# Attention and sign layer in fp32: first tile's scores taken ahead of the slots, TensorE given early transposes, the last three tiles' output spread over five PSUM banks

### What does this kernel compute?

```python
# x (8, 1024, 256) fp32, 16 heads of 16
def _local_mask(seq_len):
    i = jnp.arange(seq_len)[:, None]
    j = jnp.arange(seq_len)[None, :]
    return (j <= i) & (j >= i - 128)

h = layernorm(x)
q, k, v = (h @ W.T + b for each of Wq, Wk, Wv)
scores = jnp.einsum('bqhd,bkhd->bhqk', q, k) * 0.25
scores = jnp.where(mask, scores, -10000.0)
attn = softmax(scores) + 1e-09
ctx = jnp.einsum('bhqk,bkhd->bqhd', attn, v).reshape(B, S, 256)
x = x + ctx @ Wo.T + bo
x = x + jnp.einsum('bsi,oi->bso', layernorm(x), jnp.sign(weight))
```

### Which lines change?

Start. TensorE runs 28 transposes of the identity into a PSUM bank ahead of its first real one. The scores of tile 0, fills 0 to 3, and their exponentials are taken before the slots, between the three groups of maxima of tile 2, and are left out of slot 0. Tile 1's first group of maxima is put ahead of the transpose of tile 0's maxima. The negative maxima of tiles 0, 1 and 2 and the first pair's rows of ones are sent by DMAs from ScalarE's queue. GpSimd makes the second set of windows before the second pair's reciprocal root, and zeroes the second pair's columns of `q_stack` alone before those of pairs 2 and 3.

End. On TensorE, ScalarE, VectorE and GpSimd the four draining slots are replaced by written-out sequences in which tiles 5, 6 and 7 overlap: the transposed context sums use bank `gc`, the transposed context `gb`, the output projection `ga`, the transposed residual and the second layer the two `mx` banks. GpSimd masks the second half of the last tile's probabilities before the reciprocal root of tile 4. SyncE keeps the four draining slots.

```diff
--- before.py
+++ after.py
@@ -38,6 +38,8 @@
 MASKED = -1e30
 SUMS = 3 * DK + 1
 SC_FILLS = 8
+AHEAD = 4
+WARM = 28
 
...
         gb = bank("gb")
         gc = bank("gc")
...
@@ -227,10 +230,23 @@
             for b in range(BATCHES):
                 for t in range(TILES):
                     slot(b, t)
-            for t in range(4):
-                slot(BATCHES, t)
 
         block = ctx.enter_context(nc.Block())
+
+        def stack_ones(eng, i):
+            eng.wait_ge(ones_done, 1)
+            eng.wait_ge(k_zeroed, i + 1)
+            for c in range(C):
+                at = 64 * c + 3 * DK
+                eng.dma_start(k_stack[at:at + 1, HB * c:HB * (c + 1), 2 * P * i:2 * P * (i + 1)].bitcast(F32),
+                              ones[0:HB, :]).then_inc(ones_stacked[i], 16)
+
+        def stack_nmax(eng, b, t):
+            i, _ = halves(t)
+            eng.wait_ge(nm_done, TILES * b + t + 1)
+            at = 3 * DK
+            eng.dma_start(q_stack[at:at + 65:64, :, P * t:P * (t + 1)].bitcast(F32),
+                          nmax_t[:, i, :].bitcast(F32)).then_inc(nmax_stacked[i], 16)
 
         @block.sync
...
@@ -249,7 +265,7 @@
 
                 wait(sp, sc_filled, SC_FILLS * (TILES * (b - 1) + 2 * p + 2))
                 if g < PAIRS:
-                    sp.wait_ge(q_zeroed, 1 if g == 0 else 2)
...
@@ -304,8 +313,8 @@
                         stack_q(*part["k"], r)
                 if part["ks"]:
                     stack_k(*part["ks"])
-                if part["nm"]:
-                    stack_nmax(*part["nm"])
+                if part["nm"] and (b, t) != (0, 0):
+                    stack_nmax(sp, *part["nm"])
                 if part["load"]:
                     load_x(*part["load"])
...
@@ -333,18 +336,15 @@
             stack_q(0, 0, 1)
             set_k_max(0, 0)
             stack_q(0, 0, 2)
-            sp.wait_ge(ones_done, 1)
-            stack_ones(0)
             stack_k(0, 0)
             stack_q(0, 1, 0)
             set_k_max(0, 1)
-            stack_nmax(0, 0)
             stack_q(0, 1, 1)
-            stack_nmax(0, 1)
             stack_q(0, 1, 2)
             load_x(0, 3)
-            stack_ones(1)
             run(sp, slot)
+            for t in range(4):
+                slot(BATCHES, t)
             for i in range(2):
                 sp.wait_ge(y_stored[i], 16 * (NT // 2))
 
...
                 rows = slice(64 * rg, 64 * rg + QB)
                 pool.wait_ge(pool_setup, 3)
-                pool.wait_ge(nmr1_done, rg + 1)
+                if rg == 0:
+                    pool.wait_ge(nmr1_done, 1)
...
@@ -447,21 +450,30 @@
                     mask_probs(*now, 0)
                 if part["op"] and t == 3:
                     add_biases(*part["op"])
+                if (b, t) == (LAST, TILES - 1):
+                    mask_probs(b, t, 1)
                 if part["op"]:
                     rsqrt2(*part["op"])
 
             rsqrt1(0, 0)
             make_windows(0)
+            make_windows(1)
             rsqrt1(0, 1)
-            make_windows(1)
             g.memset(k_stack[:, :, 0:2 * P].bitcast(F32), 0.0).then_inc(k_zeroed, 1)
-            g.memset(q_stack[:, :, 2 * P:].bitcast(F32), 0.0).then_inc(q_zeroed, 1)
+            g.memset(q_stack[:, :, 2 * P:4 * P].bitcast(F32), 0.0).then_inc(q_zeroed, 1)
             rsqrt1(0, 2)
             g.memset(v_ones[:, :, :, DK:], 1.0).then_inc(memset_done, 1)
             sum_v(0, 0)
+            g.memset(q_stack[:, :, 4 * P:].bitcast(F32), 0.0).then_inc(q_zeroed, 1)
             g.memset(k_stack[:, :, 2 * P:].bitcast(F32), 0.0).then_inc(k_zeroed, 1)
             sum_v(0, 1)
             run(pool, slot)
+            add_biases(LAST, 5)
+            add_biases(LAST, 6)
+            rsqrt2(LAST, 5)
+            add_biases(LAST, 7)
+            rsqrt2(LAST, 6)
+            rsqrt2(LAST, 7)
 
         @block.scalar
...
@@ -533,8 +545,10 @@
                 a.activation(v_ones[:, 2 * p:2 * p + 2, :, 0:DK],
                              bank[:, :].rearrange("p (t h d) -> p t h d", t=2, h=H), ACT.Copy).then_inc(v_done, 1)
 
-            def exp(b, t, f):
-                n = TILES * b + t
+            def exp(b, t, f, ahead=False):
...
@@ -583,6 +597,8 @@
                 op, ff, k, pv = (part[n] for n in ("op", "ff", "k", "pv"))
                 if part["nm"]:
                     nmax_part(*part["nm"])
+                if (b, t) == (0, 0):
+                    stack_nmax(act, *part["nm"])
                 if now:
                     exp(b, t, 0)
...
             v_part(0, 0, ga)
             w_part("o")
+            stack_ones(act, 0)
             q_part(0, 1)
             k_part(0, 1, pv_bank)
             k_16_part(0, 1)
             nmax_part(0, 0)
-            v_part(0, 1, ga)
+            stack_nmax(act, 0, 0)
             norm1(0, 2)
             nmax_part(0, 1)
+            stack_nmax(act, 0, 1)
+            v_part(0, 1, ga)
+            exp(0, 0, 0, True)
+            exp(0, 0, 1, True)
             xt_part(0, 2, pv_bank)
+            exp(0, 0, 2, True)
+            exp(0, 0, 3, True)
             q_part(0, 2)
             v_part(0, 2, ga)
             run(act, slot)
+            second_hi(LAST, 4, late_t2)
+            first_hi(LAST, 5)
+            sums(LAST, 7)
+            first_hi(LAST, 6)
+            second_hi(LAST, 5, late_t2)
+            first_hi(LAST, 7)
+            second_hi(LAST, 6, late_t2)
+            second_hi(LAST, 7, late_t2)
 
         @block.vector
...
@@ -762,17 +793,17 @@
                 v.tensor_tensor(ct_lo[:, :, :], gb[:, 0:D].rearrange("p (c q) -> p c q", c=C),
                                 ct_hi[:, :, :].bitcast(F32), ALU.subtract).then_inc(ct_lo_done, 1)
 
-            def second_lo(b, t):
+            def second_lo(b, t, bank=gb):
...
@@ -890,20 +921,40 @@
             xt_part(0, 1, sc_bank[1])
             split_w(3, "o")
             stats1(0, 2)
-            for i in range(MXG):
-                row_max(0, 0, i, mx_turn(0, i))
+            for t in range(2):
+                for i in range(MXG):
+                    row_max(0, t, i, mx_turn(t, i))
             q_part(0, 1)
+            row_max(0, 2, 0)
             k_part(0, 1, pv_bank)
-            for i in range(MXG):
-                row_max(0, 1, i, mx_turn(1, i))
+            row_max(0, 2, 1)
             xt_part(0, 2, pv_bank)
-            for i in range(MXG):
-                row_max(0, 2, i, mx_turn(2, i))
+            row_max(0, 2, 2)
             q_part(0, 2)
             dve.wait_ge(b_loaded, 64)
             v.scalar_tensor_tensor(bvs[:, :], bv[:, :], ROWS * SPREAD, bv[:, :], ALU.mult, ALU.add).then_inc(bvs_done, 1)
             dve.wait_ge(bvs_done, 1)
             run(dve, slot)
+            normalise(LAST, 5, gc)
+            second_lo(LAST, 4, late_t2)
+            first_lo(LAST, 5)
+            normalise(LAST, 6, gc)
+            finish(LAST, 4, late_ff)
+            residual(LAST, 5)
+            stats2(LAST, 5)
+            first_lo(LAST, 6)
+            second_lo(LAST, 5, late_t2)
+            normalise(LAST, 7, gc)
+            residual(LAST, 6)
+            stats2(LAST, 6)
+            finish(LAST, 5, late_ff)
+            first_lo(LAST, 7)
+            second_lo(LAST, 6, late_t2)
+            residual(LAST, 7)
+            stats2(LAST, 7)
+            finish(LAST, 6, late_ff)
+            second_lo(LAST, 7, late_t2)
+            finish(LAST, 7, late_ff)
 
         @block.tensor
...
-            def turn_u(b, t):
+            def turn_u(b, t, bank=ga):
                 n = TILES * b + t
                 pe.wait_ge(u_done, n + 1)
 
-                wait(pe, x2_done, n)
+                if bank is ga:
+                    wait(pe, x2_done, n)
+                else:
+                    pe.wait_ge(cx_done, n)
                 for cg in range(4):
-                    last = nc.tensor.transpose(ga[:, P * cg:P * (cg + 1)], u[:, t % 2, P * cg:P * (cg + 1)], ident[:, :])
+                    last = nc.tensor.transpose(bank[:, P * cg:P * (cg + 1)], u[:, t % 2, P * cg:P * (cg + 1)], ident[:, :])
                 last.then_inc(ut_filled, 1)
 
-            def turn_c(b, t):
+            def turn_c(b, t, late=False):
                 n = TILES * b + t
                 pe.wait_ge(cx_done, n + 1)
 
-                wait(pe, t2_lo_done, n)
+                if late:
+                    pe.wait_ge(ct_lo_done, n)
+                else:
+                    wait(pe, t2_lo_done, n)
                 if n == 0:
                     pe.wait_ge(nm_done, 6)
...
-            def turn_x2(b, t, later):
+            def turn_x2(b, t, later, bank=gb):
                 n = TILES * b + t
                 pe.wait_ge(x2_done, n + 1)
 
                 if later:
                     pe.wait_ge(nm_done, n + 7)
+                elif bank is gb:
+                    pe.wait_ge(ct_lo_done, n + 1)
                 else:
-                    pe.wait_ge(ct_lo_done, n + 1)
+                    pe.wait_ge(mx_done, MXG * NT)
+                    pe.wait_ge(t2_lo_done, n)
```

(111 more changed lines are left out.)

### Where does the old version spend its time?

One profiled execution on the slowest core, in us unless ns is written; L12 is line 12 of the kernel. 1 busy time (PEld: TensorE's weight loads), 2 busy tenths in 40 slices (PEclk: granted clock), 3 DMA queues, 4 the chain that ended last, 5 costly groups with the idle time before them and its releaser, 6 DMA issues.

```text
span 727.4 us, 31464 instructions
## 1 busy us (share of the span) xinstructions
PE 667.2 (92%) x13076; PEld 593.4 (82%) x13076; DVE 493.5 (68%) x1043; ACT 484.9 (67%) x1061; POOL 457.5 (63%) x650
## 2 busy tenths in 40 slices
PE   4579999999999999999999999999999999998874
PEld 4468888888988988888998888889888889887663
DVE  4544777777777777787677777677777777766434
ACT  4346777776767666777767677686767777675631
POOL 7924467766666667656666676475667666566652
PEclk9767999999999999999999999999999999999999
DMA  4957477876777676775767767675686757665401
GB/s 140 118 79 114 91 125 134 133 126 110 123 134 127 114 123 127 136 121 107 129 129 129 111 130 121 105 133 111 115 139 118 135 113 124 127 111 99 74 30 37
DMA packets 94940, 83.73 MB, mean 115 GB/s; under 512 B 10416, under 2 KB 94800, under 8 KB 94800
## 3 DMA queue, kind: packets, MB, share of 16 engines
q1 hardware_dynamic: 93440, 80.42, 63.0%
q10 hardware_dynamic: 1360, 1.31, 0.5%
HBM read 18.22 MB, written 8.39 MB: 37 GB/s over the span
## 4 chain that ended last, share of the span: by engine, by line
PE 77%; DMA 7%; DVE 5%; SPq 4%; issue 4%; ACT 2%; POOL 1%; DVEq 0%; ACTq 0%; POOLq 0%
PE gc L916 17%; PE sc L1050 16%; PE ga L916 12%; PE pv L1066 12%; DMA q_stack<-nmax_t 6%; PE mx L1007 5%; PE mx L1013 4%; PE ga L1076 3%; SPq L256 3%; DVE nmax L724 3%; PE gc L931 2%; PE gb L1105 2%; PE gb L1088 2%; ACT prob L548 1%; DMA k_stack<-k_hi 1%
## 5 line engine op out<-in xcount | busy, mean ns | idle before, releaser
L548 ACT ACTIVATE prob<-sc 128x512 f32<-128x512 f32 x448 | 259.2, 598 | 99.2 <-PE sc L1050 95.4
L724 DVE TENSOR_REDUCE nmax<-mx 128x6 f32<-128x960 f32 x189 | 197.1, 1043 | 75.6 <-PE mx L1013 74.4
L1050 PE MATMUL sc<-q_stack,k_stack 128*128 128x256 f32 (+1 forms) x1024 | 210.2, 305 | 8.9 <-DMA q_stack<-nmax_t 4.6
L1050 PEld LDWEIGHTS sc<-q_stack,k_stack 128*128 128x128 f32 x1024 | 150.6, 191 | 24.0 <-DMA q_stack<-nmax_t 7.2
L432 POOL TENSOR_SCALAR ve<-mv 128x1 f32<-128x1 f32 x64 | 14.2, 222 | 215.5 <-DVE mv L796 213.9
L419 POOL TENSOR_SCALAR_AFFINE_SELECT prob<-prob 128x1024 f32<-128x1024 f32 x128 | 139.8, 1092 | 0.0
L416 POOL TENSOR_SCALAR_AFFINE_SELECT prob<-prob 128x1024 f32<-128x1024 f32 x112 | 122.3, 1092 | 17.8 <-ACT prob L548 17.8
L1066 PE MATMUL pv<-prob,v_ones 128*32 128x128 f32 x3840 | 120.2, 277 | 1.0 <-POOL prob L419 0.7
L1066 PEld LDWEIGHTS pv<-prob,v_ones 128*32 128x32 f32 x3840 | 102.3, 111 | 10.2 <-POOL prob L419 1.0
L1013 PE MATMUL mx<-k_max,q_stack 16*32 16x160 bf16 x4032 | 72.0, 231 | 5.2 <-issue 5.2
L762 DVE TENSOR_TENSOR ct_lo<-gb,ct_hi 128x256 fp32r<-128x256 f32 x64 | 26.9, 420 | 45.1 <-ACT ct_hi L565 44.7
(11 more groups left out here) (149 smaller groups left out, 1409.2 us busy)
## 6 DMA issues: line engine op xcount, KB each, us to landing
q_stack<-q_hi SPq DMA_DIRECT2D x128, 128.0 KB, 3.6
k_stack<-k_hi SPq DMA_DIRECT2D x128, 128.0 KB, 4.4
xs<-x SPq DMA_DIRECT2D x32, 256.0 KB, 4.5
q_stack<-q_lo SPq DMA_DIRECT2D x64, 128.0 KB
k_stack<-k_lo SPq DMA_DIRECT2D x64, 128.0 KB, 4.2
xr<-x SPq DMA_DIRECT2D x64, 128.0 KB, 2.0
out<-x SPq DMA_DIRECT2D x64, 128.0 KB, 2.1
k_max<-k SPq DMA_DIRECT2D x64, 64.0 KB, 3.4
```

The lines of the kernel that those rows point to most:

```text
L548: a.activation(prob[:, own:nxt + 1:nxt - own, 2 * f:2 * f + 2, :], sc, ACT.Exp, scale=SCALE).then_inc(exp_done, 1)
L724: v.tensor_reduce(nmax[:, n % 2, :].rearrange("p (r h) -> p r h", r=C)[:, :, h0:h0 + m], banks[:, :, 0:WIN * m].rearrange("p r (h k) -> p ...
L1050: last = mm(sc_bank[f % 2][:, 2 * P * j:2 * P * j + q], k_stack[:, h, ak:ak + P], q_stack[:, h % HB, P * t:P * t + q], start=True, stop=True)
```

### How fast was the old version?

| | before |
|---|---|
| time, median of 3 | 728.42 us (723.81 to 730.84) |
| profiled execution | 729.17 us, span 727.4 us |
| PE busy | 667.2 us (92%) |
| PEld busy | 593.4 us (82%) |
| DVE busy | 493.5 us (68%) |
| ACT busy | 484.9 us (67%) |
| POOL busy | 457.5 us (63%) |
| chain that ended last | PE 77%, DMA 7%, DVE 5%, SPq 4%, issue 4% |
| mean granted TensorE clock | 0.975 of full |

### Faster or slower?

Faster: a run takes 0.66% less time than it did.

| | before | after |
|---|---|---|
| time, median of 18 runs each | 729.22 us (720.84 to 732.38) | 723.07 us (718.66 to 726.87) |
| ratio | | 0.9934 (95% interval 0.9913 to 0.9956) |
| profiled execution, span | 727.4 us | 721.2 us |
| PE busy | 667.2 us (92%) | 669.8 us (93%) |
| mean granted clock | 0.975 | 0.977 |

The kernel is 0.7% faster by the ratio, clear of noise, and 6.15 us by the medians. In the code after, line 1103 is the score product, 1132 the transpose of the context sums, 1119 the product of probabilities and values, 967 the projections and the second layer, 420 the mask of a tile's own half, 806 the last sum of a tile. The residual transposes and second layers of the drain lie in `late_t2, late_ff = mx_banks[:, 0, :], mx_banks[:, 1, :]`.

What follows compares the result with a forecast made beforehand. It held the middle bound by TensorE and left alone, with gains only at the start and in the drain: 728.4 - 4 - 4 = 720.4 us, a little less for the clock, so 720.2 us, range 714.5 to 727.

Steps and rivals of the forecast that it cites:

- faster by over 1%: Whole kernel: the forecast gave this outcome a chance of 0.56, against 0.40 for within 1% and 0.04 for slower.
- the start's 4 us: Start: 2 us from fills moved off slot 0 plus 2 us from operands of pair 1 arriving sooner.
- Four fills moved ahead: Start: four fills and their exponentials, moved into TensorE's idle stretch, take about 2 us off slot 0.
- GpSimd's new order: Start: zeroing of k_stack begins some 2.5 us earlier, so pair 1's operands arrive sooner; counted as 2 us.
- VectorE's maxima: Start: said to set the pace once pair 1's operands arrive sooner, so the gain was counted as 2 us.
- counted nothing sure and up to 4 us below: Start: the clock may stay or return high earlier; no sure gain, but up to 4 us widens the range downwards.
- The drain's 4 us: Drain: own banks and the earlier mask save 4 us, of which the mask allows most.
- take turns on two banks: Drain: tiles 5 and 6 took turns on ga and gb; the last tile's 7.7 us chain no bank shortens.
- The mask: Drain: it starts 3.7 us after the last exponential, behind tile 4's statistics on GpSimd; allows most of the 4 us.
- The forecast 3.5 us a tile: Drain: with own banks, VectorE, working in order, sets about 3.5 us a tile.
- The wait forecast for the store of tile 5: Drain: the last residual was to wait for tile 5's store to free its buffer; no separate size given.

Runs made afterwards that it cites:

- the six experiments: Start alone 1.0008 of before, drain alone 0.9870, mask alone 0.9973, whole change without early transposes 0.9887, start alone without them 1.0035, changed kernel again 0.9918.

### Why the prediction came near in time and missed in its parts

**What the change gave.** The main cause of the gain is the new order of the drain with its own banks; the two came together, and no run separates order from banks. With the new drain and the old start the kernel took 721.09 us, 0.9870 of before; with the new start and the old drain 730.69 us, 1.0008 of before. In the traces, the time from the copy of the sums of tile 61 (tile 5 of the last batch) to the end is 32.9 us in the mean of four profiles of the old drain (30.1 to 35.0) and 25.7 us in four of the new (24.9 to 26.5): 7.2 us less. Tile 61 is reached at 692.8 us in the mean of three profiles with the old start and 694.0 us in five with the new, 1.2 us later, but single profiles spread over 2 us with the old start and over 5 us with the new, so this term is not told from nothing. Minus 7.2 and plus 1.2 is minus 6.0 us; the medians give minus 6.15, an agreement that the spread makes partly luck. The new drain alone gave more than the whole change (0.9870 against 0.9934 and, again, 0.9918). Its six runs had a mean clock of 0.983, the whole change's 0.978 and 0.980; how much of the difference the start costs stays open.

**The total.** The prediction took 4 us off the start and 4 us off the drain for 720.2 us, in a range of 714.5 to 727, and held faster by over 1% for likelier than within 1%. The time was 723.07 us, in the range, but by two terms that were mis-sized in opposite directions, which is luck: the start gave nothing that the times can tell, and the drain nearly twice its term (7.2 us in the traces, 5.2 of it at full clock). The ratio, 0.9934, lies within 1%.

**The step that failed: the start's 4 us.** It had two terms, each read from rows that did not bound the start.
- Four fills moved ahead were to take 2 us off slot 0. From the transpose that opens slot 0 to that of slot 1, the three profiles with the fills in it give 9.7 us and four of the five without 9.04 to 9.05 us: 0.6 us. (The fifth, 7.77 us, had full clock from 45 us on.) And the place they went to was not idle in the end. In all five profiles of the new start TensorE still waits 1.8 to 2.8 us ahead of the first early fill, in after behind the DMA of the negative maxima, and from there to slot 0 the chain runs on TensorE without a pause, mostly at half clock. The chain of after, from 20 to 50 us, has the four fills on it with 1.19, 0.43 and 0.72 us, 2.3 us in all, ahead of a slot that they shorten by 0.6:

```profile
31.20 5.30 DMA q_stack<-nmax_t
36.50 1.52 issue
38.02 1.19 PE sc L1103 x4
...
40.95 0.43 PE sc L1103 x2
...
41.87 0.72 PE sc L1103 x2
42.60 2.69 PE gc L967 x12
45.28 1.93 PE ga L967 x12
```

- GpSimd's new order was to bring the operands 2 us sooner. It did zero `k_stack` sooner (16.65 us in after, 18.53 before; 2.5 us had been forecast), but the windows now stand ahead of the second pair's reciprocal root, which the projections wait for. Before, and with the new start without the early transposes, the timelines show it:

```profile
14.99 0.19 POOL L393 TENSOR_TENSOR nmr<-nm,rs 128x2 f32<-128x2 f32 x1
...
16.37 0.66 PE L931 MATMUL sc<-ident,xn 128*128 128x128 f32 x4
```

```profile
10.83 2.76 POOL L378 TENSOR_SCALAR_AFFINE_SELECT window<-window 32x640 bf16<-32x640 bf16 x3
...
15.85 0.76 POOL L393 TENSOR_TENSOR nmr<-nm,rs 128x2 f32<-128x2 f32 x1
17.78 0.66 PE L945 MATMUL sc<-ident,xn 128*128 128x128 f32 x4 [1.12 <-ACT xn L487]
```

The product that ends the root is over at 16.61 us instead of 15.18, the second pair's transposes start 1.4 us later, and so do the first maxima, at 24.44 us against 23.03. From the first maxima to slot 0 the two take the same time, 23.8 and 23.65 us, so the delay is carried through: slot 0 opens 1.6 us later for 0.6 us saved in it. (What the other parts of the new start won on that way must then have gone to the early fills; no run takes the fills out alone.) VectorE's maxima did not set the pace there, as the prediction had it: on the chain from 20 to 50 us they have 27.6% before, but 7.4% in this profile and 9.9% in after, where the DMA of the negative maxima and TensorE stand in their place.

**The early transposes.** The prediction counted nothing sure and up to 4 us below. In the five profiles without them the granted clock stays full to 26 us or beyond. In the three with them it fell to half at 12.1 us (after), in the window from 10 to 12 us (only the start new) and at about 16 us (second profile of the changed kernel). The windows from 12 to 16 us, of before and then of after, have the granted clock in the third place from the end:

```profile
12.00:16.00 4.00, 4.00 (x22) 4.00 (x21) 2.74 (x10) 1.62 (x4) 2.61 (x7) 1.00 0.00 0
```

```profile
12.00:16.00 4.00, 3.78 (x20) 3.57 (x18) 3.96 (x9) 0.84 (x2) 3.46 (x6) 0.57 0.07 16
```

Ahead of its fall in after, TensorE had run the transposes from 1.97 to 6.86 us and then, up to 11.18 us, worked for 0.66 us and otherwise waited for the normalised rows and their low parts. The three profiles with transposes have the first maxima at 25.6 to 27.2 us, those with the new start without them at 24.4 to 24.5. Two things came back: the first four real transposes are 0.4 us shorter (0.66 against 1.09 us), and the clock, low earlier, is full again from 26 to 30 us (0.50 there in before). Slot 0 opens at 46.2 to 47.3 us in the three, against 48.1 and 48.3 us in the two with the new start without them, so that by slot 0 the transposes had won 1.3 us on the means, although the first maxima come later. The times do not settle whether the net is a loss: without them the whole change measured 0.9887 and with them 0.9934 and 0.9918, but the start alone 1.0035 without and 1.0008 with. The Trainium skill, "TensorE: Matmul & The Clock Gate", Part 1, says that "the default state is throttled, and activity releases the throttle"; the record has 1.00 from the start in both, while four transposes took 1.09 us, as long as four at 17.44 us of the second profile of after, at a recorded 0.50 (1.12 us). So the durations agree with the page where the recorded clock does not.

**Where an early lead went.** The changed kernel leads by 2.7 us at tile 0 and trails by 0.3 us at tile 11. Its lead was mostly the clock in the fifties, which came back early in that execution (0.94 from 56 to 60 us, against 0.50), as it did in the profile with only the mask moved, whose start is that of before and which led by 2.2 us. Its loss came with waits of TensorE that have no releaser, between identical neighbours. The timelines of after at tile 9 and of before at another tile show one each:

```profile
154.97 0.25 PE L1064 MATMUL mx<-k_max,q_stack 16*32 16x160 bf16 x8
156.60 0.26 PE L1064 MATMUL mx<-k_max,q_stack 16*32 16x160 bf16 x8 [1.38 <-issue]
```

```profile
403.91 0.32 PE L1013 MATMUL mx<-k_max,q_stack 16*32 16x160 bf16 x14
405.61 0.24 PE L1013 MATMUL mx<-k_max,q_stack 16*32 16x160 bf16 x2 [1.39 <-issue]
```

Such waits of 1 to 2 us stand near 156, 220, 368 and 614 us in all three profiles with the transposes, and near 404, 470, 490 and 554 us in all five without them (within some 3 us of these places). The set goes with the 28 transposes, whatever else differs. In after, waits of 0.80 us at 117.5, 1.24 us at 135.9 and 1.38 us at 156.6 stand in the three tiles (6, 8 and 10) in which the lead shrinks by 0.9 to 1.0 us each. Later it comes back: from tile 33 to tile 42, where before has four of its own, 4.8 us together, the three profiles with the transposes gain 4.7 to 5.7 us on it at full clock, while the two with the new start without them, which have waits near the same places, lose 0.3 and 0.5. That they are waits for the instruction stream is argued, not shown. The Trainium skill, "Runtime: NRT & Kernel Launch", Instruction fetch mechanics, has each engine refill its instruction memory in blocks through a DMA queue of its own, at a cost that is mostly hidden. These waits of 1.0 to 2.0 us are not hidden, but whether they are refills no run shows. TensorE runs 18 matmuls per us (13076 in 727.4 us), so 28 more move a given place of the program by about 1.6 us (an estimate), while the waits moved from 404 us to 368 and 156; the places would not simply have shifted.

**The drain's 4 us: the place right, the size and the reason not.** The prediction had tiles 5 and 6 take turns on two banks ahead of the last one, and there the gain lies. Before to after, the last product of probabilities and values comes 1.3 us sooner behind the copy of the previous tile's sums, the last transposes of sums 4.3 us sooner behind that product (4.5 us against 8.9), and the last tile's chain is 0.4 us longer: 5.2 us. The mask, of which the prediction said that it allows most, gave nothing: moved alone (0.9973 of before, 0.9939 to 1.0007) it ended 3.7 us sooner, and the last product of probabilities and values still started 5.2 us after the copy of the sums, as before, since on TensorE it stands behind tile 4's second layer. With the second layer put behind it and in another bank the product follows in 4.0 us, and the last two transposes of sums are 2.65 us apart instead of 5.4. The forecast 3.5 us a tile was near for two of three, as the final sums of after are 4.0, 3.3 and 1.6 us apart; VectorE was busy 7.6 of the 10 us from 709 to 719 us, TensorE 6.7. The wait forecast for the store of tile 5 did not bind: the last residual at 715.92 us was released by its own output projection. The old drain also met low clock in three of four profiles, the new in two of four, which the sum left out. From 717 us to the end the granted clock was 0.50 with only the start new, while the same drain kept full clock up to 722 us in another profile and took 30.1 us instead of 34.8; the new drain took 24.9 us at full clock and 26.4 with a low stretch. At full clock, then, the new order is worth 5.2 us, and the rest of the 7.2 is clock. A straight fit of 98 times, of the six experiments and of before beside them, to the kernel, the chip and the mean granted clock agrees: at equal clock the new drain alone gains 5.7 us (give or take 1.3), the new start alone gains 1.8 us with the transposes and loses 0.5 us without them (give or take 1.0 each, so that the loss is not told from nothing), and 0.01 of mean clock goes with 4.0 us. By this fit the start with the transposes gives back in clock what it gains at equal clock: its runs had a mean clock of 0.969 against 0.975, about 2 us. What sets the clock later in an execution no run shows.

### To carry to other kernels

In a drain, ask which instruction stands ahead of the wanted one on the same in-order engine before pricing the wait that its data has: the mask was ready 3.9 us before its product started, and only the reordering on TensorE used it. Moving work into an idle stretch is worth what the slot it leaves becomes shorter by (0.6 us here), not the work's own duration, less what it adds to the chain where it goes (2.3 us here); and an engine reordered to bring one operand sooner must be checked for what it now delays on the chain (1.4 us here). A profile of one execution can lead or trail by 2 to 4 us in the middle through the clock and through waits that stand at fixed places of one program; take marks at several tiles, from several profiles.

### What did the runs show of the hardware?

With 28 transposes ahead of the first real matmul and a pause behind them, the half clock came sooner: it fell at 10 to 16 us in the three profiles with the 28 transposes, and not before 26 us in the five without them. The mean granted clock of an execution goes with its time: single runs of the unchanged kernel went from 0.967 and 734.5 us to 0.985 and 724.2 us. Adding 28 transposes moved TensorE's waits without a releaser, 1.0 to 2.0 us each, from one fixed set of places to another.
